# Image projection first on TensorE, image products with the message weights inside the attention loop, output weights loaded later

**Profile.** How to read it: one execution, slowest core, us unless ns; L and a number is a source line. 1 busy time by engine, 2 the same in 40 slices (tenths; PEclk the granted TensorE clock), 3 DMA queues, 4 the chain that set the end, 5 groups by cost and what they waited for, 6 DMA issues and landing times.

```text
span 814.3 us, 10700 instructions
## 1 busy us (share of the span) xinstructions
PE 707.2 (87%) x3108; PEld 404.3 (50%) x3109; DVE 480.8 (59%) x1249; ACT 275.8 (34%) x350; POOL 143.4 (18%) x135
## 2 busy tenths in 40 slices
PE   3899888887999999999995599999990799999980
PEld 2573323332445456666664366566650444666660
DVE  4219999997881222232145557777773782376876
ACT  4429888881113112121221122222220443123310
POOL 5000000000000000000000157777755700000000
PEclk9978999999999999999997589999996799999995
DMA  8500000002100000000018924333425810000102
GB/s 315 207 0 1 2 1 1 1 1 105 52 0 27 0 1 27 27 10 18 27 39 275 406 69 129 109 124 103 127 71 180 274 47 0 2 1 0 53 1 103
DMA packets 29582, 59.69 MB, mean 73 GB/s; under 512 B 3457, under 2 KB 9473, under 8 KB 29154
## 3 DMA queue, kind: packets, MB, share of 16 engines
q1 hardware_dynamic: 23410, 41.53, 14.2%
q0 software_dynamic: 4400, 14.42, 5.9%
q10 hardware_dynamic: 1728, 3.15, 1.0%
HBM read 44.67 MB, written 14.42 MB: 73 GB/s over the span
## 4 chain that ended last, share of the span: by engine, by line
PE 63%; DVE 12%; issue 10%; DVEq 7%; DMA 4%; ACT 2%; SPq 1%
PE ps L722 6%; PE ps L826 6%; DVEq L1244 5%; PE ps L887 5%; PE ps L685 5%; PE ps L708 5%; PE ps L844 5%; PE ps L901 5%; PE ps L736 4%; PE ps L735 4%; PE ps L919 3%; PE ps L918 3%; DVE counts L1248 3%; PE ps L587 3%; DMA arena<-in_ffn_gamma_dram 2%
## 5 line engine op out<-in xcount | busy, mean ns | idle before, releaser
L984 ACT ACTIVATE arena<-arena,img_bias 128x1536 f32<-128x1536 f32 x72 | 111.3, 1573 | 17.4 <-PE ps L616 16.2
L507 POOL DMA_INDIRECT work<-tokens_dram,tok x24 | 23.7, 989 | 449.3 <-DVE tok L1476 443.8
L942 ACT ACTIVATE work_r<-counts 128x1536 fp32r<-128x1536 uint16 x24 | 35.5, 1483 | 132.8 <-PE ps L736 74.9
L628 PE MATMUL ps<-arena 128*128 128x288 bf16 x384 | 65.8, 294 | 16.0 <-DVE counts L1248 15.2
L826 PE MATMUL ps<-arena,work 128*128 x248 | 64.1, 404 | 6.6 <-issue 5.1
L628 PEld LDWEIGHTS ps<-arena 128*128 128x128 bf16 x384 | 30.8, 98 | 77.8 <-DVE arena L1238 36.9
L1238 DVE TENSOR_TENSOR arena<-arena,win 128x2304 bf16<-128x2304 int16 x48 | 64.9, 1351 | 0.0
L1417 DVE SCALAR_TENSOR_TENSOR arena<-ps,arena 128x512 f32<-128x512 f32 x12 | 8.3, 691 | 95.8 <-PE ps L736 95.8
L616 PE MATMUL ps<-arena,work 128*32 128x384 f32 x576 | 62.9, 510 | 0.3 <-DVE loose L1266 0.3
L735 PE MATMUL ps<-rows_hi,work_r 128*128 128x512 f32 x144 | 61.1, 424 | 0.0
L918 PE MATMUL ps<-rows_hi,work_r 128*128 128x512 f32 x144 | 60.5, 420 | 0.0
(11 more groups left out here) (240 smaller groups left out, 1114.0 us busy)
## 6 DMA issues: line engine op xcount, KB each, us to landing
expert_rows_dram<-work SPq DMA_DIRECT2D x31, 256.0 KB, 2.0
arena<-in_x_dram SPq DMA_DIRECT2D x6, 1024.0 KB, 8.3
arena<-in_w_dram SPq DMA_DIRECT2D x1, 4096.0 KB, 19.8
tokens_dram<-arena ACTq DMA_DIRECT2D x12, 256.0 KB, 2.0
out_dram<-arena SPq DMA_DIRECT2D x3, 1024.0 KB, 4.3
arena<-in_wim_dram SPq DMA_DIRECT2D x1, 2048.0 KB, 14.7
arena<-in_wap_dram SPq DMA_DIRECT2D x1, 2048.0 KB
arena<-in_w_dram SPq DMA_DIRECT2D x1, 2048.0 KB, 8.3
```

The costliest lines, as they stand in the source:

```text
L628: last = mm(ps[:, 2 + (q // GC) % 4, 0:WW], oh_lo[pair % 4][:, a, :, c], oh_win[pair % 4][:, a, :, c], start=(q % GC == 0), stop=(q % GC = ...
L984: nc.scalar.activation(tanh_t[u][:, m, :], node_proj[:, m, :], ACT.Tanh, bias=img_bias[:, m, bass.ds(r, 1)]).then_inc(tanh_sb, 1)
```

**Old kernel.**

| what | value |
|---|---|
| time, median of 3 runs (lowest to highest) | 815.58 us (815.06 to 817.87) |
| the profiled execution: its time, its span | 816.16 us, 814.3 us |
| TensorE busy | 707.2 us, 87% of the span |
| VectorE busy | 480.8 us, 59% |
| ScalarE busy | 275.8 us, 34% |
| GpSimd busy | 143.4 us, 18% |
| HBM traffic, mean over the span | 73 GB/s |

**Computes.**

```python
node_proj = h @ Wf + bf                                   # 1536 x 256
img_proj = img_feats @ Wi + bi                            # 36 x 256
logits = (tanh(node_proj[:, None, :] + img_proj) @ Wa)[..., 0] + ba[0]
att = softmax(logits, axis=1)                             # 1536 x 36
img = einsum('nr,rd->nd', att, img_feats)
h1 = h @ Wn + bn
neigh = segment_sum(h1[src], dst, num_segments=N)
msg = neigh + img @ Wim + bim
out = relu(concatenate([msg, h1], axis=1) @ Wap + bap)
```

**Patch.**

- The image rows and Wi are loaded right behind the first group of x; the 32 products of the image projection become TensorE's first work, ahead of all turns.
- The 64 context products leave their place ahead of the attention loop. They are done inside it, four at a time, in steps 4 to 19 (`context_part`). ScalarE reads their result behind its tanh loop.
- Wim now lies where Wap will lie, so Wap is loaded only when the context products are done.
- The image output is made ahead of the turns of the logits; the bias column that it needs is written on VectorE ahead of the loop instead of behind it.
- `key_i`, a small table of constants, shares memory with another buffer.

```diff
-        wim_sb = at(AH + KI * PJ, KI * D).rearrange("p (k n) -> p k n", k=KI)
+        wim_sb = at(AW + DC * (PJ + D), KI * D).rearrange("p (k n) -> p k n", k=KI)
...
-            for g in range(XG):
+            def rows_of_x(g):
                 sp.dma_start(x_sb[:, g * GB:(g + 1) * GB, :], xb_dram[:, g * GB:(g + 1) * GB, :]).then_inc(x_in[g], 16)
+
+            rows_of_x(0)
+            sp.dma_start(img_sb[:], img).then_inc(wi_in, 16)
+            sp.dma_start(wi_sb, wi.rearrange("(k p) n -> p k n", p=P)).then_inc(wi_in, 16)
+            for g in range(1, XG):
+                rows_of_x(g)
...
-            sp.dma_start(wap_sb, wap.rearrange("(k p) n -> p k n", p=P)).then_inc(gnnw_in, 16)
...
+            sp.wait_ge(img_ps, 2)
+            sp.dma_start(wap_sb, wap.rearrange("(k p) n -> p k n", p=P)).then_inc(wap_in, 16)
...
+            pe.wait_ge(wi_in, 32)
+            for m in range(PC):
+                for k in range(KI):
+                    last = mm(ps[:, 0, m * R:(m + 1) * R], wi_sb[:, k, m * P:(m + 1) * P], img_sb[:, k, :],
+                              start=(k == 0), stop=(k == KI - 1))
+            last.then_inc(img_ps, 1)
+
             pe.wait_ge(consts_ready, 9)
...
-                    pe.wait_ge(img_in, 64)
-                    for m in range(PC):
-                        for k in range(KI):
-                            last = mm(ps[:, 0, m * R:(m + 1) * R], wi_sb[:, k, m * P:(m + 1) * P], img_sb[:, k, :],
-                                      start=(k == 0), stop=(k == KI - 1))
-                    last.then_inc(img_ps, 1)
...
-            pe.wait_ge(wim_in, 16)
-            for m in range(DC):
-                for k in range(KI):
-                    last = mm(ps[:, 6, m * R:(m + 1) * R], wim_sb[:, k, m * P:(m + 1) * P], img_sb[:, k, :],
-                              start=(k == 0), stop=(k == KI - 1))
-            last.then_inc(img_ps, 1)
...
+            def context_part(i):
+
+                for m, k in ((2 * i // KI, 2 * i % KI), (2 * i // KI, 2 * i % KI + 1)):
+                    last = mm(ps[:, 6, m * R:(m + 1) * R], wim_sb[:, k, m * P:(m + 1) * P], img_sb[:, k, :],
+                              start=(k == 0), stop=(k == KI - 1))
+                if 2 * i + 2 == DC * KI:
+                    last.then_inc(img_ps, 1)
+
+            pe.wait_ge(wim_in, 16)
             for r in range(R):
                 for m in range(PC):
                     logits_part(r, m)
                     n = PC * r + m
+                    if 4 <= n < 4 + DC * KI // 2:
+                        context_part(n - 4)
                     for q in range(EC * n // (PC * R), EC * (n + 1) // (PC * R)):
                         window_chunk(q // GC, q // OC, q)
...
+            pe.wait_ge(wap_in, 16)
+            pe.wait_ge(img_ctx_ready, 2)
+            for k in range(DC):
+                last = mm(ps[0:RA, 6, :], ctx_T[:, k, :], wap_sb[:, k, :], start=(k == 0), stop=(k == DC - 1))
+            last.then_inc(img_out_ps, 1)
             pe.wait_ge(logits_sb, 2)
...
-            pe.wait_ge(gnnw_in, 96)
-            pe.wait_ge(img_ctx_ready, 2)
-            for k in range(DC):
-                last = mm(ps[0:RA, 6, :], ctx_T[:, k, :], wap_sb[:, k, :], start=(k == 0), stop=(k == DC - 1))
-            last.then_inc(img_out_ps, 1)
+            pe.wait_ge(gnnw_in, 64)
...
             tanh_region(0, 0, None)
-            act.wait_ge(img_ps, 2)
-            evac(ctx_T[:, :, 0:R], ps[:, 6, 0:DC * R].rearrange("p (m r) -> p m r", m=DC)).then_inc(img_ctx_ready, 1)
             tanh_region(1, 1, None)
...
+            act.wait_ge(img_ps, 2)
+            evac(ctx_T[:, :, 0:R], ps[:, 6, 0:DC * R].rearrange("p (m r) -> p m r", m=DC)).then_inc(img_ctx_ready, 1)
             act.wait_ge(att_ps, PC * R)
...
+            dve.wait_ge(bim_in, 16)
+            v.tensor_copy(ctx_T[:, :, R], bim_sb[:]).then_inc(img_ctx_ready, 1)
             dve.wait_ge(attw_in, 48)
             link(v.memset(wa_col, 0.0))
...
-            dve.wait_ge(gnnw_in, 96)
-            v.tensor_copy(ctx_T[:, :, R], bim_sb[:]).then_inc(img_ctx_ready, 1)
```

More of the change, by code:

```diff
@@ L203, in gnn_moe_kernel @@
         iota_p = sb("iota_p", [P, 1])
-        key_i = sb("key_i", [P, 48], I32)
+        key_i = work[:, 256:304].bitcast(I32)
         first_key = sb("first_key", [P, 48])
@@ L276, in gnn_moe_kernel @@
         edges_in = sem("edges_in")
+        wi_in = sem("wi_in")
+        bim_in = sem("bim_in")
+        wap_in = sem("wap_in")
         img_in = sem("img_in")
@@ L407, in _ @@
             sp.dma_start(ba_sb[:], ba.partition_broadcast(P)).then_inc(attw_in, 16)
-            sp.dma_start(img_sb[:], img).then_inc(img_in, 16)
             sp.dma_start(bfi[:, 0, :], bf).then_inc(img_in, 16)
             sp.dma_start(bfi[:, 1, :], bi).then_inc(img_in, 16)
-            sp.dma_start(wi_sb, wi.rearrange("(k p) n -> p k n", p=P)).then_inc(img_in, 16)
             sp.dma_start(wim_sb, wim.rearrange("(k p) n -> p k n", p=P)).then_inc(wim_in, 16)
+            sp.dma_start(bim_sb[:], bim).then_inc(bim_in, 16)
             sp.dma_start(wn_sb, wn.rearrange("(k p) n -> p k n", p=P)).then_inc(gnnw_in, 16)
-            sp.dma_start(wap_sb, wap.rearrange("(k p) n -> p k n", p=P)).then_inc(gnnw_in, 16)
             sp.dma_start(bn_sb[:], bn).then_inc(gnnw_in, 16)
-            sp.dma_start(bim_sb[:], bim).then_inc(gnnw_in, 16)
             sp.wait_ge(img_out_zero, 1)
@@ L494, in _ @@
             pool.iota(iota_i[:], pattern=[[1, P]], base=0, channel_multiplier=0).then_inc(consts_ready, 1)
-            pool.iota(key_i[:], pattern=[[0, 3], [1, 16]], base=-32, channel_multiplier=0).then_inc(consts_ready, 1)
+            pool.iota(key_i, pattern=[[0, 3], [1, 16]], base=-32, channel_multiplier=0).then_inc(consts_ready, 1)
             pool.iota(iota_pi[:], pattern=[[1, 1]], base=0, channel_multiplier=1).then_inc(consts_ready, 1)
@@ L1003, in h1_tile @@
                                      bias=bn_sb[:, m:m + 1]).then_inc(h1_sb, 1)
-            act.wait_ge(gnnw_in, 96)
+            act.wait_ge(gnnw_in, 64)
             for t in range(DC):
@@ L1208, in _ @@
             v.tensor_copy(iota_f[:], iota_i[:])
-            v.tensor_copy(first_key[:], key_i[:])
+            v.tensor_copy(first_key[:], key_i)
             v.memset(one_f[:], 1.0)
@@ L1249, in window_add @@
                                 ALU.add).then_inc(win_bank_free, 1)
-            dve.wait_ge(img_in, 64)
+            dve.wait_ge(img_in, 32)
             link(v.tensor_tensor(bfi_sum[:], bfi[:, 0, :], bfi[:, 1, :], ALU.add))
```

**Effect.** The edit saved 1.2% of the run time.

The changed kernel takes 805.68 us (median; 802.84 to 807.90), the kernel before 815.32 us in the same comparison (812.95 to 817.87): 9.6 us less. The ratio is 0.9879, with a 95% interval of 0.9831 to 0.9927, which is 6 to 14 us.

What follows compares the result with a forecast made beforehand. TensorE was taken to set the time up to the attention loop, VectorE inside it. The terms -15.3 + 4 + 1.5 - 3.4 gave -13.2 us, so 802.4 us, range 798 to 809.

Steps and rivals of the forecast that it cites:

- What leaves the path: Ahead of the attention loop: image projection, context and the last group's slower products leave the chain, together 15.3 us less.
- 1.85 us of clock: Last group's 16 products ahead of the loop: with the thin image products gone, 7.12 us instead of 8.97.
- The leading projection's price: At the kernel's start: weights land at about 10 us, projection works 5 to 7 us, turns begin some 4 us late.
- The loop: Attention loop: context overfills TensorE by some 4 us over 16 steps; VectorE's lead hides most; 1.5 us charged.
- Behind the loop: Image output no longer waits 2.4 us for VectorE's bias copy and may run about 1 us faster; 3.4 us less.
- The way to a slower kernel: In the loop: thin products hold the clock near half for 16 steps, about 26 us more; slower by over 0.3%: 0.05.

**Why the prediction was right, and where its sum was off.**

The forecast was 802.4 us with a range of 798 to 809; measured were 805.68. Direction and range held; the gain was 9.6 us where 13.2 were forecast.

- **The main cause.** The gain comes from the 64 context products that leave the serial path ahead of the attention loop and go where TensorE has time left. With that part alone (projection, its loads and image output as before, Wap's late load kept) the kernel took 808.00 us against 815.28, a ratio of 0.9908 (0.9874 to 0.9942); with the leading projection alone 813.65 us, 0.9968 (0.9943 to 0.9992); with the new order of the image output alone 813.95 us, 0.9993 (0.9966 to 1.0020). The product of the three is 0.987, the whole change measured 0.9879. The leading projection's interval only just leaves out 1, and the quotients of the medians are 0.991, 0.998 and 0.998, so the last two are not told apart.
- **What leaves the path** was forecast as 15.3 us (4.80 us of image projection, 8.63 us of context, 1.85 us of clock). The profiles show 4.80 + 8.63 + 2.09 = 15.5 us (the last group's products took 8.97 us at a granted clock of 0.78 and take 6.88 at 1.00). Right.
- **The leading projection's price**, the turns that start some 4 us late, was forecast as 4 us. The first group's products started at 21.34 instead of 17.25 us, 4.09 us later: the projection began at 9.90 us, when its weights had landed, and its 32 products took 7.04 us where they had taken 4.80. So the lead alone is worth only 4.80 + 2.09 - 4.09 = 2.8 us; with it alone the h1 products started 2.1 us earlier, in an execution whose weights landed 0.8 us later. Right.
- **The loop** is the step that failed: "Over 16 steps that is some 4 us too much, of which VectorE's lead of two pairs of one-hot rows should hide most; I charge 1.5 us." The loop became 3.7 us longer, and not for the reason given. What the forecast overlooked is that the context products had covered ScalarE's last eviction, its load of the tanh table and the first tanh tile. Without them TensorE idled 3.7 us at the loop's mouth and began its first reduction 2.93 us behind VectorE's first one-hot row; before it began 0.07 us behind it. Its clock was low there (0.71 over the next 9.5 us; the first two steps took 2.75 us each, against 1.53 at the full clock), as it had been before the change (0.50 over the loop's first 4 us), when TensorE was on time and VectorE hardly waited. The late start and the low clock together used up the lead that should have hidden the context. With the tanh table loaded 1.28 us earlier and the same context products in the loop, the first steps ran at the full clock, the stretch from the loop's first row to the h1 products fell from 144.16 to 140.47 us, and VectorE's waits for TensorE from 4.6 to 0.4 us, which is what the kernel before had: the context in the loop is then free. With the idle wait filled by useless products and the table left late it was 141.71 us. So, with the late start as it was, the low clock cost about 2.45 us and the late table 1.2. The eviction itself, uncovered as well, cost another 0.57 us ahead of the loop.
- **Behind the loop** 3.4 us were forecast. The stretch to the h1 products shrank from 8.64 to 4.36 us, by 4.28: the wait of 2.4 us went, and the image output took 3.56 us instead of 5.29, where the forecast gave it 1 us. Right in kind, somewhat small. On top of the moved context the new order is worth 2.6 us of this: with the context moved and the old order the image output took 3.60 us behind a wait of 2.3, and the stretch 6.94 us.
- **Behind the h1 products** the forecast had nothing. The profiled execution, the slowest of four, lost 3.1 us there: one pass of products over h1 took 42.38 instead of 41.20 us, the expert stage's last weight rows landed after 19.07 instead of 18.09 us, and TensorE's clock came back later in the expert stage (0.50 and 0.86 in two stretches that had 0.78 and 0.97). The first two do not explain it: with the idle wait filled they were 42.78 and 19.41 us, with the context moved alone 42.60 and 19.11, and these kernels needed 608.7 and 607.6 us behind h1, against 608.6 before. The kernel with the filled wait has the new order too and kept a clock of 0.78 and 0.93, so no run ties this loss to a part of the change. Its cause stays open, and it may be no more than the spread of single executions: 20 of the kernel before ran from 810.80 to 820.19 us.
- **The way to a slower kernel** (a half clock through all steps with context, 828 us) did not come: the granted clock was 1.00 over those 16 steps, in which wide products stand between the thin ones. Whether that is the reason was not tested.

All differences together: -15.5 + 4.1 + 0.6 + 3.7 - 4.3 + 3.1 = -8.3 us, the difference of the two profiled spans. Against the forecast of -13.2 us, 2.2 us are missing in the loop, 0.6 at the eviction and 3.1 behind h1; the stretch from the loop's end to h1 gave 0.9 more.

**What to carry to other kernels.**

Work that moves into another engine's shadow is nearly free only if the receiving engine is on time; look at what the moved work had covered in its old place (here an eviction, a table load and the first tile), since that becomes the new path. A short idle stretch on TensorE can cost twice, once as waiting and once as the clock behind it (1.2 and 2.45 us here), so load a table while its engine waits anyway. Check a gain at the end of the kernel too: with the order of one output changed alone, h1 came 4.3 us sooner behind the loop, but the kernel's ratio of 0.9993 (0.9966 to 1.0020) could not be told from no change.

**What the runs showed of the hardware that was not expected.**

- Idle time on TensorE of 3.7 us was followed by products at half pace (1.51 us for eight that take 0.85), idle time of 2.45 us at the same place was not. With the context moved alone, the same 3.7 us were followed by eight products in 0.85 us and only then by eight in 1.51. Elsewhere an idle time of some 2.35 us was followed by the image output in 5.29 us (granted clock 0.68) in two kernels and in 3.60 us (1.00) in two others, so the length of the gap alone does not decide. The Trainium skill ("TensorE: Matmul & The Clock Gate", "Part 1: The HAM clock gate") says that the throttled state is the default and activity releases it; these traces agree as far as they go: 1.00, which is 2.4 GHz, over the 31.5 us in which TensorE worked without a gap, and 0.71, so partly at 1.2 GHz, over the 9.5 us behind the idle 3.7. In the kernel before, the clock was low (0.50 over 4 us) at the same place with hardly a gap (0.28 us), behind 64 thin products, so an idle gap is not all that lowers it.
- The table load for tanh took 1.28 us. The Trainium skill ("ScalarE activation tables: per-element evaluation and per-set limits", "What a function is on this engine") gives 1283 ns for it; the trace agrees. It was worth more than its length: with the load taken off the path the stretch was 3.7 us shorter, and the first products behind the gap ran at the full pace (0.85 us for eight instead of 1.51).
- The 32 thin products took 7.04 us as TensorE's first work in every kernel that had them there, and 4.25 to 5.52 us behind wide products. The granted clock does not account for it: the profile shows 1.00 over the 7.04 us and 0.80 to 0.60 over the shorter ones. The cause is open. The turns that follow were little faster for them (3.56 to 3.63 us for 16, against 3.9 before).
